# Second expert stage: rows weighted in their slot and scattered with addition onto the residual

## What was changed

For f = 1 alone, a new DRAM table `sum_tab` holds the residual plus 128 rows for the empty slots; it is filled from `xcur` in the first phase. The two weights of each row are written, as a pair of numbers, into two new columns behind the row in `xn_tab`, so the gather brings them along; VectorE works out each slot's weight from the pair (`gain`) and multiplies the result with it. `give` scatters with addition into `sum_tab`, and each waits for the one before it to land, since a row comes in two blocks. The third phase is a copy from `sum_tab` to the output, from DRAM to DRAM. The two weights are worked out earlier in the first phase. The diff, cut to its core:

```diff
-        xn_tab = [nc.dram_tensor(f"xn_tab{f}", (N, D), F32).ap() for f in range(2)]
-        y_tab = [nc.dram_tensor(f"y_tab{f}", (2 * N + 128 * FFN[f]["NBLK"], D), F32).ap() for f in range(2)]
+        xn_tab = [nc.dram_tensor(f"xn_tab{f}", (N, D + 2 * f), F32).ap() for f in range(2)]
+        y_tab = nc.dram_tensor("y_tab", (2 * N + 128 * FFN[0]["NBLK"], D), F32).ap()
+        sum_tab = nc.dram_tensor("sum_tab", (N + 128, D), F32).ap()
...
+                pair = sb(name + "pair", [W, NW, 2], F32, keep) if f == 1 else None
+                later = sb(name + "later", [128, NBLK], F32, keep) if f == 1 else None
...
-                        sp.wait_ge(s_xn[f], 32 * len(GROUPS))
+                        if f == 0:
+                            sp.wait_ge(s_xn[f], 32 * len(GROUPS))
+                        else:
+                            split_rows(sp, lambda lo, hi: sum_tab[0:N, :].rearrange("(w p) d -> p w d", p=W)[lo:hi],
+                                       lambda lo, hi: xcur[lo:hi, 0:NW, :], s_init)
+                            for c in range(KC):
+                                sp.dma_start(sum_tab[N:N + 128, c * 128:(c + 1) * 128], ones[:]).then_inc(s_init, 16)
+                            sp.wait_ge(s_pair, 1)
+                            sp.dma_start(xn_tab[f].rearrange("(w p) d -> p w d", p=W)[:, :, D:D + 2], pair[:],
+                                         allow_slow_non_contiguous=True).then_inc(s_xn[f], 16)
+                            sp.wait_ge(s_xn[f], 32 * len(GROUPS) + 16)
...
+                        if f == 1:
+                            v.drain()
+                            v.tensor_copy(pair[:, :, 0], wt2[0][:])
+                            v.tensor_tensor(pair[:, :, 1], wt2[1][:], wt2[0][:], ALU.subtract)
+                            v.drain().then_inc(s_pair, 1)
...
+                            v.tensor_scalar(later[:], filled_by, float(N), None, ALU.is_gt)
+                            vd(v.tensor_tensor(first_tok[:], first_tok[:], second[:], ALU.add))
+                            v.tensor_copy(tok[:], first_tok[:])
+                            vd(v.tensor_tensor(home[:], first_tok[:], filled[:], ALU.add))
...
-                            g.indirect_dma_start(out=y_tab[f], in_=yb[k][:], in_offset=None,
-                                                 out_offset=bass.IndirectOffsetOnAxis(ap=home[:, b:b + 1], axis=0)
-                                                 ).then_inc(s_st[k], 16)
+                            if f == 0:
+                                g.indirect_dma_start(out=y_tab, in_=yb[k][:], in_offset=None,
+                                                     out_offset=bass.IndirectOffsetOnAxis(ap=home[:, b:b + 1], axis=0)
+                                                     ).then_inc(s_st[k], 16)
+                                return
+                            if b == 0:
+                                pool.wait_ge(s_init, 64)
+                            else:
+                                pool.wait_ge(s_st[(b - 1) % KS], 16 * ((b - 1) // KS + 1))
+                            g.indirect_dma_start(out=sum_tab, in_=yb[k][:], in_offset=None,
+                                                 out_offset=bass.IndirectOffsetOnAxis(ap=home[:, b:b + 1], axis=0),
+                                                 compute_op=ALU.add).then_inc(s_st[k], 16)
...
+                            if f == 1:
+                                pool.wait_ge(s_gain, b - KS + 1)
...
+                                if not isinstance(b, int) or b >= KS:
+                                    dve.wait_ge(s_ys, b - 1)
+                                v.scalar_tensor_tensor(out=gain[:, k:k + 1], in0=xb[k][:, D + 1:D + 2],
+                                                       scalar=later[:, bass.ds(b, 1)], in1=xb[k][:, D:D + 1],
+                                                       op0=ALU.mult, op1=ALU.add).then_inc(s_gain, 1)
...
-                            v.tensor_tensor(yb[k][:], p_y[k % 2][:, 0:D],
-                                            b2[:, bass.ds(ex, 1), :].rearrange("p a m -> p (a m)"), ALU.add
-                                            ).then_inc(s_ys, 1)
+                            bias = b2[:, bass.ds(ex, 1), :].rearrange("p a m -> p (a m)")
+                            if f == 0:
+                                v.tensor_tensor(yb[k][:], p_y[k % 2][:, 0:D], bias, ALU.add).then_inc(s_ys, 1)
+                                return
+                            v.tensor_tensor(yt[k % 2][:], p_y[k % 2][:, 0:D], bias, ALU.add).then_inc(s_yt, 1)
+                            dve.wait_ge(s_yt, b + 1)
+                            v.tensor_scalar(yb[k][:], yt[k % 2][:], gain[:, k:k + 1], None, ALU.mult).then_inc(s_ys, 1)
...
-                        @block.vector
-                        def _(dve):
-                            for w in range(NW):
-                                dve.wait_ge(s_got[w // CH], 64)
-                                weighted(dve, 0, xcur, got, w, s_c)
-                                if w >= 1:
-                                    dve.wait_ge(s_c, w)
-                                    weighted(dve, 1, xcur, got, w - 1, s_used)
-                            dve.wait_ge(s_c, NW)
-                            weighted(dve, 1, xcur, got, NW - 1, s_used)
-
                         @block.sync
                         def _(sp):
-                            fetch_results(sp, got, s_got)
-                            outs = t["out"].rearrange("(w p) d -> p w d", p=W)
-                            for w in range(0, NW, 5):
-                                sp.wait_ge(s_used, w + 5)
-                                split_rows(sp, lambda lo, hi: outs[lo:hi, w:w + 5, :],
-                                           lambda lo, hi: xcur[lo:hi, w:w + 5, :], s_out)
-                            sp.wait_ge(s_out, 32 * (NW // 5))
-                            for c in range(NW // CH):
-                                sp.wait_ge(s_got[c], 64)
+                            split_rows(sp, lambda lo, hi: t["out"].rearrange("(p w) d -> p (w d)", p=W)[lo:hi],
+                                       lambda lo, hi: sum_tab[0:N, :].rearrange("(p w) d -> p (w d)", p=W)[lo:hi], s_out)
+                            sp.wait_ge(s_out, 32)
...
```

More of the change, by code:

```diff
@@ L1125, in _ @@
                             sp.wait_ge(s_norm if l == 1 else s_st, w1)
-                            split_rows(sp, lambda lo, hi: xn_rows[lo:hi, w0:w1, :],
+                            split_rows(sp, lambda lo, hi: xn_rows[lo:hi, w0:w1, 0:D],
                                        lambda lo, hi: z[lo:hi, w0:w1, :], s_xn[f])
@@ L1483, in experts @@
                 s_res = gather_sem(name + "res")
+                s_init = gather_sem(name + "init")
                 def fetch(sp):
@@ L1510, in experts @@
                         arr(n, (128, NBLK)) for n in ("spare", "filled", "first_tok", "second")]
+                    s_pair = sem(name + "pair")
                     p_rank = ph.enter_context(nc.psum_tensor(name + "p_rank", [W, 512], F32))
@@ L1531, in _ @@
                                allow_small_or_imprecise_dtypes=True).then_inc(s_const, 1)
-                        g.iota(spare[:], pattern=[[128, NBLK]], base=2 * N + 1, channel_multiplier=1,
+                        g.iota(spare[:], pattern=[[128 if f == 0 else 0, NBLK]], base=2 * N + 1 if f == 0 else N,
+                               channel_multiplier=1,
                                allow_small_or_imprecise_dtypes=True).then_inc(s_const, 1)
@@ L1619, in _ @@
                                                   op0=ALU.mult, op1=ALU.add))
+                        dve.wait_ge(s_ee, 1)
+                        vd(v.tensor_scalar(dd[:], ee[:], 1.0, None, ALU.add))
+                        vd(v.reciprocal(wt2[0][:], dd[:]))
+                        v.tensor_tensor(wt2[1][:], ee[:], wt2[0][:], ALU.mult)
+                        if f == 1:
[3 more added lines that the diff above has]
+                            v.drain().then_inc(s_pair, 1)
                         tick = ticket[:].rearrange("p k w -> p (k w)")
@@ L1633, in _ @@
                         vd(v.tensor_scalar(bexp[:], bsum[:], NE - 1.0, None, ALU.min))
[L1634 to L1637, removed]
                         dve.wait_ge(s_slot, 1)
@@ L1644, in _ @@
                         vd(v.tensor_scalar(second[:], filled_by, float(N), -float(N), ALU.is_gt, ALU.mult))
-                        v.tensor_tensor(tok[:], first_tok[:], second[:], ALU.add)
-                        vd(v.scalar_tensor_tensor(out=home[:], in0=filled_by, scalar=-1.0, in1=filled[:],
-                                                  op0=ALU.add, op1=ALU.add))
+                        if f == 0:
+                            v.tensor_tensor(tok[:], first_tok[:], second[:], ALU.add)
+                            vd(v.scalar_tensor_tensor(out=home[:], in0=filled_by, scalar=-1.0, in1=filled[:],
```

(16 more changed lines are left out.)

## The computation

```python
x = x + _L0_gnn_ref(...)
x = x + _L0_ffn_ref(...)          # 16 experts, F = 512
x = x + _L1_gnn_ref(...)
x = x + _L1_ffn_ref(...)          # 8 experts, H = 1024, the last part

# _L1_ffn_ref
logits = xt @ Wr + br
top_p, top_idx = jax.lax.top_k(jax.nn.softmax(logits), 2)
weights = top_p / top_p.sum(axis=-1, keepdims=True)
xe = layernorm(xt) * ln_g + ln_b                    # ln_g, ln_b of the expert
y = gelu(xe @ W1 + b1) @ W2 + b2                    # of the expert
out = weights[0] * y[first expert] + weights[1] * y[second expert]
```

## Where the time went without the edit

| what | us |
|---|---|
| time, median of 3 runs | 3348.54 (3344.36 to 3350.97) |
| the profiled execution's own time | 3358.09 |
| its span in the trace | 3355.4 |
| TensorE matmuls busy | 2593.1 (77% of the span) |
| VectorE busy | 1984.4 (59%) |
| GpSimd busy | 1726.5 (51%) |
| ScalarE busy | 1275.5 (38%) |

### Its profile

How to read it: one execution, slowest core, us unless ns; L and a number is a source line. 1 busy time by engine, 2 the same in 40 slices (tenths; PEclk the granted TensorE clock), 3 DMA queues, 4 the chain that set the end, 5 groups by cost and what they waited for, 6 DMA issues and landing times. The chain is left out here.

```text
span 3355.4 us, 54286 instructions
## 1 busy us (share of the span) xinstructions
PE 2593.1 (77%) x12364; PEld 2106.2 (63%) x12365; DVE 1984.4 (59%) x4555; ACT 1275.5 (38%) x2941; POOL 1726.5 (51%) x1726
## 2 busy tenths in 40 slices
PE   4588888875787888766995758888888656799993
PEld 3466666654566666665995436666666535799993
DVE  4577677764676676755223748888888843411112
ACT  3333333323333333341231245656666324133331
POOL 0677777723777777501552047777777370122220
PEclk9677676786776776866997878888888876799997
DMA  5566666614666666415777268778888302555555
GB/s 98 151 156 159 158 157 156 156 45 120 157 154 155 154 154 153 107 39 201 213 211 178 67 188 229 225 229 235 235 233 232 101 0 64 207 176 187 179 182 151
DMA packets 210652, 532.87 MB, mean 159 GB/s; under 512 B 61685, under 2 KB 101984, under 8 KB 202394
## 3 DMA queue, kind: packets, MB, share of 16 engines
q0 software_dynamic: 95136, 281.78, 32.5%
q1 hardware_dynamic: 112761, 248.51, 23.9%
q10 hardware_dynamic: 2688, 1.82, 0.2%
HBM read 492.29 MB, written 39.68 MB: 159 GB/s over the span
## 5 line engine op out<-in xcount | busy, mean ns | idle before, releaser
L661 POOL DMA_INDIRECT e_rowbuf<-row_tab,e_idx x1422 | 1408.8, 991 | 771.3 <-issue 332.5
L131 PE MATMUL e_p_z<-e_rowbuf,e_hot 125*126 125x264 f32 (+2 forms) x2880 | 920.2, 475 | 28.6 <-DVE e_rowbuf L928 17.3
L131 PEld LDWEIGHTS e_p_z<-e_rowbuf,e_hot 125*126 125x126 f32 x2880 | 641.3, 233 | 184.3 <-issue 49.5
L734 ACT ACTIVATE e_zb<-e_p_z 30x264 f32<-30x264 f32 (+1 forms) x480 | 174.3, 378 | 509.9 <-PE e_p_z L131 506.7
L1785 ACT ACTIVATE x_ht<-x_p_h,x_pack 128x128 f32<-128x128 f32 x704 | 200.7, 368 | 437.2 <-PE x_p_h L131 437.2
L131 PE MATMUL e_p_q<-z,e_codet 125*125 x960 | 309.2, 484 | 72.7 <-issue 52.6
L131 PEld LDWEIGHTS x_p_h<-x_xt,x_pack 128*128 128x128 f32 x2816 | 336.6, 194 | 5.9
L131 PE MATMUL x_p_h<-x_xt,x_pack 128*128 128x128 f32 x2816 | 336.9, 277 | 0.0
L131 PE MATMUL x_p_y<-x_w,x_ht 128*128 x1408 | 323.5, 380 | 0.0
L1706 POOL DMA_INDIRECT y_tab<-x_yb,x_home x120 | 119.2, 994 | 394.3 <-DVE x_yb L1813 391.0
L131 PEld LDWEIGHTS e_p_q<-dwin,e_codet 125*125 125x125 f32 x1920 | 268.3, 224 | 77.5 <-issue 74.4
(11 more groups left out here) (335 smaller groups left out, 3038.5 us busy)
## 6 DMA issues: line engine op xcount, KB each, us to landing
e_codet<-code_tab SPq DMA_DIRECT2D x144, 610.4 KB
x_pack<-in_pack SPq DMA_DIRECT2D x56, 1030.0 KB, 5.1
x_pack<-in_pack SPq DMA_DIRECT2D x64, 516.0 KB, 3.6
e_rowbuf<-row_tab,e_idx POOLq DMA_INDIRECT x1422
x_got<-y_tab SPq DMA_DIRECT2D x20, 560.0 KB
x_w<-in_w SPq DMA_DIRECT2D x16, 512.0 KB, 8.5
x_w<-in_w SPq DMA_DIRECT2D x8, 1024.0 KB, 12.7
row_tab<-kv SPq DMA_DIRECT2D x5, 1120.0 KB
```

What stands on the lines that cost most here:

```text
L131: return nc.tensor.matmul(*args, **kw)
L661: g.indirect_dma_start(out=rowbuf[k][:, q, 0:ATT[l]["ROW"]], out_offset=None, in_=row_tab[l], in_offset=bass.IndirectOffsetOnAxis(ap=idx[k ...
L734: a.activation(zb[k][96:W + 1, g, :], p_z[g % NZ][96:W + 1, 0:RW], ACT.Copy).then_inc(s_zb, 1)
```

## Measured

Run time stayed within half a per cent, down by 0.43%.

The change makes the kernel faster: 3335.57 us (median of 8 runs, 3328.49 to 3344.4) against 3347.9 us (8 runs, 3344.36 to 3353.36), a ratio of 0.9957 with a 95% interval of 0.9947 to 0.9968, which is 14 us (11 to 18); the two medians alone differ by 12.3 us, inside that interval.

What follows compares the result with a forecast made beforehand. The prediction took TensorE to pace the last stage's blocks before the change and the chain of additions after it. Its terms, -20 + 20 + 45, gave about 40 us slower after rounding down for overlap: 3388 us, range 3332 to 3475 us.

Steps and rivals of the forecast that it cites:

- a shorter tail: End of the kernel: the 38.4 us tail becomes a copy estimated at 18 us, a gain of 20 us.
- a later first block: Ahead of the last stage's blocks: filling the table (13 us) and the weight pairs (25 us) delay the first block 20 us.
- stores in a chain that becomes the pace of the blocks: Last stage's blocks: each chained addition takes 8.0 us against a block's 7.17 us, 45 us over 56 stores.
- the rival that it held unlikely: Last stage: additions land like plain stores, pairs hide behind the ranking, only the tail's 20 us count, 3328 us; faster 0.18.

## Afterwards

### Why the prediction was wrong

The prediction said 40 us slower, with chances of 0.18 for faster, as the sum of three terms, rounded down for overlap: a shorter tail, -20; a later first block, +20; and stores in a chain that becomes the pace of the blocks, +45. The time fell by 14 us (11 to 18), to 3335.57 us. The first term was about right; the other two were wrong, and a cost that it didn't name took back a part of the gain. What happened is close to the rival that it held unlikely: additions that land as fast as plain stores, TensorE still setting the pace, and 3328 us. The measured time lies inside the range of 3332 to 3475 us, near its lower end, but by this rival's mechanism and not by that of the sum.

**The main cause of the gain is the tail.** Reading both expert results of each row back, weighting them and writing the sum took 38.4 us at the end of the kernel; the copy from the table to the output takes 13.1 us. With the copy alone put into the kernel before, in place of its last phase, it became 27 us faster (22 to 33). The prediction had 18 us for the copy, so 20 of gain; its two transfers landed 11.3 and 11.6 us after their issue, under the 12.5 us that the prediction had for the bytes alone.

**The step that failed is the chain.** In the change each addition waits for the one before it to land. The prediction priced this as 0.99 us of GpSimd and 5.5 us to landing, 6.5 us for a plain store, and with 1.5 us more, which it took from no row, 8.0 us for an addition, over the block's 7.17 us. Both numbers were wrong. The time to landing counts from the start of GpSimd's instruction, so the 0.99 us was counted twice: the last addition but one started at 3301.60 us and had landed at 3305.25, with GpSimd's 1.55 us inside. And an addition lands after 5.4 us of median, where the prediction's 5.5 and 1.5 make 7, though GpSimd's own part rose from 0.99 to 1.59 us; with plain stores in the same chain it was 5.1 us. So the chain had up to 1.8 us of room in each block, or some 1.1 us by an estimate that adds the 0.7 us from that landing at 3305.25 to the start of the last addition at 3305.98. GpSimd waited 55 times for VectorE's result and once, after the last block, for an addition, and the blocks kept their period (7.19 us against 7.17). With plain stores in the chain the last stage took 488.8 us, with additions 488.1: the additions cost the blocks nothing that these traces show.

The Trainium skill, "DMA: Bandwidth & Descriptors", in "Rules for kernel authors", says that an accumulate reads its destination and writes it later, with nothing to hold the bytes in between, so that another write landing there is lost, and that the earlier DMA's semaphore is to be waited for. That is why the chain is needed; no run here leaves it out, and the trace shows that in 54 of the 55 cases the earlier addition had landed before VectorE's next result was there.

**The later first block was mis-sized: 3.3 us, not 20.** From the first instruction of the ranking to the first gather of the blocks it took 42.4 us before and 45.7 after, by these two lines of each trace, before and then after:

```profile
L1570 DVE TENSOR_REDUCE x_top<-mcode x1: 364/364/364, 2844.9 to 2844.9; 125x25 f32<-125x200 f32 x1
L1699 POOL DMA_INDIRECT x_xb<-xn_tab,x_tok x56: 940/962/1066, 2887.3 to 3273.0; - x56
...
L1586 DVE TENSOR_REDUCE x_top<-mcode x1: 364/364/364, 2842.6 to 2842.6; 125x25 f32<-125x200 f32 x1
L1729 POOL DMA_INDIRECT x_xb<-xn_tab,x_tok x56: 943/983/1049, 2888.3 to 3274.7; - x56
```

The prediction put 13 us for filling the new table with the residual and 25 us for the pairs of weights behind the transfers of the second weights, as if the blocks had to wait for most of it. But the ranking itself lasts some 40 us, and the DMA engines had room in it (0.66 busy over 40 us before, 0.91 after). The pairs were cheap too. The window of 2878 to 2888 us after, with queue, packets, MB and share of 16 engines:

```profile
DMA packets 3175, 0.05 MB, mean 5 GB/s; under 512 B 3138, under 2 KB 3174, under 8 KB 3174
## 3 DMA queue, kind: packets, MB, share of 16 engines
q1 hardware_dynamic: 3174, 0.04, 34.1%
```

3174 packets took 0.341 x 16 x 10 us, 17 ns each; the 40 ns that the prediction took for a packet came from another queue, with packets of 677 bytes on average. The pairs' transfer was issued at 2876.9 us and its last packets moved before 2886 us, within some 9 us, where the prediction had 25. Of the 3.3 us, 1.8 are VectorE's ranking, whose last instruction starts later (40.5 us after the first one before, 42.3 after), with the pairs' arithmetic in it; the rest lies between its end and the first gather, where the phase also waits for the pairs. How that rest divides was not tried.

**What was missed is a loss ahead of the last stage, of some 8 us.** The last stage of the two traces, from the first instruction of the ranking to the end, is 510.5 against 488.1 us, a gain of 22.4, and the runs show 14. With the old tail put back into the changed kernel it was 12 us slower than before (6 to 17), of which the last stage of its own trace accounts for 5. The graph layers' gathers, 1422 instructions on GpSimd, are slower in the changed kernel; the kernel before, then the changed one:

```profile
L661 POOL DMA_INDIRECT e_rowbuf<-row_tab,e_idx x1422: 940/946/2492, 96.3 to 2630.2; - x178
...
L662 POOL DMA_INDIRECT e_rowbuf<-row_tab,e_idx x1422: 947/953/2547, 93.2 to 2631.3; - x178
```

With 56 additions that nothing needs put into the kernel before, they take 953 ns of median too; with one, 946; with plain stores in the changed kernel, 949. From the first gather of a layer to its last, the traces with 953 ns (three) take 5.2 us longer than those with 946 (four) in the first layer and 2.8 in the second, and in neither do the two groups overlap; in the third, where the DMA engines are 0.80 busy, they take 1.2 less. That is some 7 us in all. The moment at which the last stage begins separates the groups less well: at 2842.6, 2843.1 and 2843.7 us in the first three, and at 2829.1, 2833.3, 2836.3 and 2844.9 in the other four, the last being the long execution of the kernel before that was traced first.

A second estimate agrees: the change of a kernel's time by its runs, less the change of its last stage by its trace, is what it lost ahead of that stage. That is 7 to 8 us in the three kernels with 953 ns (the changed one, the same with the old tail, and the kernel before with 56 additions), 0.6 us with plain stores in the changed kernel, and -3 to 4 us in the three variants of the kernel before with 946 ns. The intervals of the runs alone leave each figure uncertain by 3 to 5 us. The 56 additions made the kernel before only 4 us slower (1 to 8) because its last stage was 3.6 us shorter in turn.

So the ledger is: tail -25.3; first gather +3.3; from it to the last store +1.1; from the last store to the last phase -1.5 (13.1 to 11.6 us); together -22.4 in the last stage. The 8 us ahead of it are what is left to the measured -14, and not a reading of their own; the slower layers, 7 us in the traces, go with most of them. That the slower gathers come with many additions is shown in these traces; that they are what costs the 8 us is argued, and through what additions act on gathers that run earlier is open.

### What to carry to other kernels

Before a wait is called the new pace, take from the trace from which moment the time to landing counts, and set one landing, not the sum of it and its instruction, against the period of the loop; the test afterwards is which release the engine's idle time names. Work at the end of a kernel, with nothing left to run beside it, costs its full time, so moving a combination of results into a loop that another engine paces can be nearly free. New transfers ahead of the loop cost here only what outlasted the phase that they share. And when a stage gains more than the kernel, compare the stages ahead of it over several traces, since single traces of like kernels differed here by 10 us and more.

### What the runs showed of the hardware that was not expected

An indirect scatter of 128 rows of 1 KB with addition took GpSimd 1.59 us in place of 0.99 and landed 5.4 us of median after its start in place of 5.1 in the same chain (at least 3.7 in place of 2.4). A copy of 3.2 MB from DRAM to DRAM, in two transfers, landed 11.6 us after its issue. The adding transfers put more packets on GpSimd's queue than plain stores of the same rows. The page's third part of the changed kernel:

```profile
q0 software_dynamic: 100512, 281.84, 33.4%
```

With plain stores in it the queue had 95136 packets, 5376 fewer, which is 96 for each of the 56 stores. And the three kernels with 56 additions ran the graph layers' 1422 gathers at a median of 953 ns in place of 946, though those come ahead of the additions; the changed kernel without additions ran them at 949, so the additions may not be all of it.
